# The router's first layer on VectorE, from a row passed through DRAM

**Profile.** How to read it: one execution, slowest core, us unless ns; L and a number is a source line. 1 busy time by engine, 2 the same in 40 slices (tenths; PEclk the granted TensorE clock), 3 DMA queues, 4 the chain that set the end, 5 groups by cost and what they waited for, 6 DMA issues and landing times.

```text
span 425.8 us, 6528 instructions
## 1 busy us (share of the span) xinstructions
PE 421.3 (99%) x1979; PEld 350.5 (82%) x1979; DVE 354.7 (83%) x633; ACT 288.9 (68%) x531; POOL 11.5 (3%) x22
## 2 busy tenths in 40 slices
PE   8999999999999999999999999999999999999997
PEld 5888888888888888888888888888888888889897
DVE  4987889898988989788888898879889896689883
ACT  5566586667868776676777978678687765676530
POOL 2700000000000000000000000000000000000000
PEclk9999999999999999999999999999999999999999
DMA  8512831212111120211112012611111002205353
GB/s 255 168 62 62 170 115 49 76 37 64 50 52 49 49 76 27 72 51 49 51 50 74 26 49 75 149 64 50 52 48 50 2 25 99 75 0 113 92 180 125
DMA packets 47410, 31.76 MB, mean 75 GB/s; under 512 B 20272, under 2 KB 45616, under 8 KB 47376
## 3 DMA queue, kind: packets, MB, share of 16 engines
q1 hardware_dynamic: 46288, 30.29, 24.7%
q0 software_dynamic: 512, 0.66, 0.6%
q10 hardware_dynamic: 576, 0.40, 0.3%
HBM read 27.15 MB, written 4.19 MB: 74 GB/s over the span
## 4 chain that ended last, share of the span: by engine, by line
PE 98%; DMA 1%; ACT 1%; DVE 0%; issue 0%
PE turn L1187 64%; PE acc L1187 32%; DMA logit<-in_cond_dram 1%; ACT L576 0%; PE acc L1357 0%; PE turn L1378 0%; ACT xT_hi L678 0%; ACT prob L669 0%; PE turn L1386 0%; PE turn L1379 0%; PE turn L1383 0%; PE turn L1387 0%; PE turn L1390 0%; DVE xo L1123 0%; PE acc L1287 0%; PE turn L1287 0%
## 5 line engine op out<-in xcount | busy, mean ns | idle before, releaser
L1187 PE MATMUL turn<-xT_hi,w_lo 128*128 128x512 f32 (+1 forms) x368 | 140.1, 381 | 0.0
L1187 PE MATMUL turn<-xT_hi,w_hi 128*128 128x512 f32 (+1 forms) x368 | 139.8, 380 | 0.0
L1187 PE MATMUL turn<-xT_lo,w_hi 128*128 128x512 f32 (+1 forms) x368 | 139.8, 380 | 0.0
L872 DVE TENSOR_TENSOR h_lo<-h,h_hi 128x512 fp32r<-128x512 f32 x96 | 66.5, 693 | 35.5 <-ACT h_hi L631 35.2
L1187 PEld LDWEIGHTS turn<-xT_hi,w_lo 128*128 128x128 f32 x368 | 69.2, 188 | 13.5 <-DVE kept L923 0.3
L1187 PEld LDWEIGHTS turn<-xT_hi,w_hi 128*128 128x128 f32 x368 | 69.2, 188 | 13.1
L1187 PEld LDWEIGHTS turn<-xT_lo,w_hi 128*128 128x128 f32 x368 | 69.2, 188 | 13.0
L1187 PE MATMUL acc<-h_hi,w_lo 128*128 128x512 f32 x192 | 75.0, 390 | 0.0
L1187 PE MATMUL acc<-h_hi,w_hi 128*128 128x512 f32 x192 | 74.7, 389 | 0.0
L1187 PE MATMUL acc<-h_lo,w_hi 128*128 128x512 f32 x192 | 74.7, 389 | 0.0
L631 ACT ACTIVATE h_hi<-h 128x512 fp32r<-128x512 f32 x96 | 60.4, 629 | 7.8 <-DVE h L862 7.8
(11 more groups left out here) (166 smaller groups left out, 466.7 us busy)
## 6 DMA issues: line engine op xcount, KB each, us to landing
w_raw<-n_L_cond_skill_gate_dram SPq DMA_DIRECT2D x16, 256.0 KB, 2.9
w_raw<-in_L_cond_skill_up_dram SPq DMA_DIRECT2D x16, 256.0 KB, 2.9
w_raw<-n_L_cond_skill_down_dram SPq DMA_DIRECT2D x16, 256.0 KB, 2.7
w_raw<-_L_cond_shared_down_dram SPq DMA_DIRECT2D x8, 256.0 KB, 3.0
w_raw<-_L_cond_shared_gate_dram SPq DMA_DIRECT2D x7, 256.0 KB, 3.3
w_raw<-in_L_cond_shared_up_dram SPq DMA_DIRECT2D x7, 256.0 KB, 3.0
out_dram<-xo SPq DMA_DIRECT2D x7, 256.0 KB, 3.1
xo<-in_x_dram SPq DMA_DIRECT2D x3, 512.0 KB, 5.2
```

The lines of the kernel that those rows point to most:

```text
L872: ve.tensor_tensor(h_lo[:, m % RING, :], h32[:, m % 2, :], h_hi[:, m % RING, :].bitcast(fp32), ALU.subtract).then_inc(h_split, 1)
L1187: ins = pe.matmul(o, l, r, start=start and i == 0, stop=stop and i == len(passes) - 1, skip_group_check=True)
```

**Old kernel.**

| what | value |
|---|---|
| time, median of 3 | 428.2 us |
| the profiled execution | 427.56 us, span 425.8 us |
| TensorE busy | 421.3 us, 99% of the span |
| VectorE busy | 354.7 us, 83% |
| ScalarE busy | 288.9 us, 68% |
| GpSimd busy | 11.5 us, 3% |
| chain that ended last | TensorE 98%, DMA 1%, ScalarE 1% |
| TensorE's waits in the whole span | 1.2 + 0.4 + 0.2 us |
| start to start of 512-column matmuls, 235.31 to 235.54 | 0.23 us |
| granted TensorE clock | 9 of 10 or more in every slice |

**Reference program.**

```
c    = moe(x, cond_8)                      # 2 x 1024 x 256: shared expert + the 2 best of 8
last = c[:, -1, :]                         # last token of each batch, 256 numbers
logits = gelu(last @ Wp1 + bp1) @ Wp2 + bp2    # Wp1 256 x 128, Wp2 128 x 8; exact gelu
sel  = argmax(softmax(logits))
h    = gelu(c @ W1[sel] + b1[sel])         # 256 x 512
out  = (h @ W2[sel] + b2[sel]) @ Wo + bo
y    = x + c + 0.3 * out
```

**Change tried.** Wp1 is loaded in blocks of 32 x 32 and turned by one VectorE transpose, into the part of w2_t that is free then. When the last token's column is copied, 256 single numbers are stored to a row in DRAM and loaded back onto all 128 partitions (spread_last): by GpSimd's queue for batch 0, by SyncE's for batch 1. VectorE multiplies the turned Wp1 by that row and sums along it (router_hidden), and ScalarE's Gelu reads the sum. The one-column matmuls and the copy of their result are gone. turn_wo moves from pair SWITCH + 10 to pair 19, and batch 1's router_out comes one inner product later.

```diff
--- before.py
+++ after.py
@@ -128,7 +128,7 @@
         wo_lo = sb("wo_lo", [P, KH, H], fp32r)
         ident = sb("ident", [P, P])
         zeros = sb("zeros", [P, HALF], mybir.dt.bfloat16)
-        wp1 = sb("wp1", [P, KH, P])
+        wp1_t = sb("wp1_t", [P, H])
         wp2 = sb("wp2", [P, E])
         bp1_c = sb("bp1_c", [P, 1])
         bp2_r = sb("bp2_r", [1, E])
@@ -144,7 +144,7 @@
         wmix = sb("wmix", [P, B, TOP_K])
         gain = sb("gain", [P, B * STEPS])
         nav = sb("nav", [P, 1])
-        nav_sum = sb("nav_sum", [P, 1])
+        nav_sum = sb("nav_sum", [P, B])
         table_seed = sb("table_seed", [P, 8])
         rl = sb("rl", [1, E])
         rtop = sb("rtop", [1, 8])
@@ -157,6 +157,7 @@
 
         b_kept, e_kept, up1, gate1 = (kept[:, n, :] for n in range(4))
         x01 = w2_t[:, 0:HALF]
+        wp1_q = w2_t[:, HALF:HALF + H]
         x_sum = {XT1: c32[:, 0, 0, :], XV2: c32[:, 0, 1, :], XV3: c32[:, 1, 0, :], XV4: c32[:, 1, 1, :]}
 
 
@@ -187,6 +188,10 @@
         def c_blocks(b, t):
             return c_all(b)[:, t, :, :].rearrange("p k n -> p (k n)")
 
+        def c_row(b):
+
+            return wo_q[:, b * H:(b + 1) * H]
+
         def as_c(w):
             return w[0][:, 0:4, :].rearrange("p (t k) n -> p t k n", t=2)
 
@@ -210,6 +215,7 @@
             return hf(xT_lo, h_lo, w_lo, b, t)
 
         c_turns = nc.dram_tensor("c_turns", (B, 2, P, KH * HALF), fp32, kind="Internal").ap()
+        c_last = nc.dram_tensor("c_last", (B, H), fp32, kind="Internal").ap()
         acc = ctx.enter_context(nc.psum_tensor("acc", [P, 2, KH, HALF], fp32))
         turn = ctx.enter_context(nc.psum_tensor("turn", [P, 4, HALF], fp32))
         BANK_A, BANK_B, BANK_D = (0, 3), 2, 1
@@ -281,7 +287,10 @@
         c_rows_loaded = [sem(f"c_rows_loaded{t}") for t in range(2)]
         c_added = sem("c_added")
         nav_done = sem("nav_done")
-        nav_copied = sem("nav_copied")
+        wp1_loaded = sem("wp1_loaded")
+        wp1_turned = sem("wp1_turned")
+        c_last_stored = [sem(f"c_last_stored{b}") for b in range(B)]
+        c_row_loaded = [sem(f"c_row_loaded{b}") for b in range(B)]
         nav_gelu = sem("nav_gelu")
         rlogit_done = sem("rlogit_done")
         rneg_done = sem("rneg_done")
@@ -315,6 +324,15 @@
         def wait_apart(eng, semaphore, value):
             eng.wait_ge(semaphore, value)
             eng.sem_inc(waited_apart, 1)
+
+        def spread_last(eng, b):
+
+            for k in range(KH):
+                eng.wait_ge(c_copied[k], 2 * b + 1)
+            eng.dma_start(c_last[b].rearrange("(k p) -> p k", p=P), c_all(b)[:, 1, :, HALF - 1]
+                          ).then_inc(c_last_stored[b], 16)
+            eng.wait_ge(c_last_stored[b], 16)
+            eng.dma_start(c_row(b), c_last[b].partition_broadcast(P)).then_inc(c_row_loaded[b], 16)
 
         def load_x_tile(eng, i):
             eng.dma_start(xo[:, 0, TH + i, :], x_v[0, :, TH + i, :]).then_inc(x_tile_loaded[i], 16)
@@ -444,6 +462,7 @@
                             load_expert(0)
             turn_rows(0, 1)
             turn_rows(0, 0)
+            spread_last(sp, 1)
             load_expert(1)
             for b in range(B):
                 turn_rows(1, 1 - b)
@@ -463,7 +482,9 @@
             pool.wait_ge(x_loaded[0], 16)
             pool.dma_start(wo_raw[:, :, :], Wo.rearrange("(k p) n -> p k n", p=P)).then_inc(wo_loaded, 16)
             pool.dma_start(bo_c[:, :], bo.rearrange("(k p) -> p k", p=P)).then_inc(bo_loaded, 16)
-            pool.dma_start(wp1[:, :, :], Wp1.rearrange("(k p) n -> p k n", p=P)).then_inc(router_loaded, 16)
+            for g in range(GROUPS):
+                pool.dma_start(wp1_q[g * QB:(g + 1) * QB, :].rearrange("j (r i) -> j r i", i=QB),
+                               in_blocks(Wp1, 0, g)).then_inc(wp1_loaded, 16)
             pool.dma_start(wp2[:, :], Wp2).then_inc(router_loaded, 16)
             pool.dma_start(bp1_c[:, :], bp1.rearrange("(p o) -> p o", o=1)).then_inc(router_loaded, 16)
             pool.dma_start(bp2_r[:, :], bp2.rearrange("(o n) -> o n", o=1)).then_inc(router_loaded, 16)
@@ -476,6 +497,8 @@
             pool.wait_ge(wo_step, 1)
             pool.tensor_tensor(wo_lo[:, :, :], wo_raw[:, :, :], wo_hi[:, :, :].bitcast(fp32),
                                ALU.subtract).then_inc(wo_split, 1)
+            pool.wait_ge(wo_turned, 1)
+            spread_last(pool, 0)
 
         @block.scalar
         def _(sc):
@@ -564,9 +587,11 @@
                     sc.activation(apart[:, k], c_all(b)[:, t, k, :].rearrange("p (i q n) -> p i q n", q=GROUPS, n=QB), ACT.Identity,
                                   bias=c_bias[:, k:k + 1]).then_inc(c_biased, 1)
 
-            def router_gelu(b, source):
+            def router_gelu(b):
                 sc.wait_ge(nav_done, b + 1)
-                sc.activation(nav[:, :], source, ACT.Gelu, bias=bp1_c[:, :]).then_inc(nav_gelu, 1)
+                if b:
+                    sc.wait_ge(rlogit_done, b)
+                sc.activation(nav[:, :], nav_sum[:, b:b + 1], ACT.Gelu, bias=bp1_c[:, :]).then_inc(nav_gelu, 1)
 
             def router_exp(b):
                 sc.wait_ge(rneg_done, b + 1)
@@ -588,9 +613,6 @@
                     t = (5 - k) // 2
                     round_c(0, t, 0)
                     round_c(0, t, 1)
-                if n == NAV:
-                    sc.wait_ge(nav_done, 1)
-                    sc.activation(nav_sum[:, :], turn[:, BANK_A[(n + 1) % 2], 0:1], ACT.Copy).then_inc(nav_copied, 1)
                 if k in (13, 15):
                     round_f(0, k - 13)
                     round_f(0, k - 12)
@@ -600,10 +622,9 @@
             def table_of_router(n):
 
                 if n == NAV:
-                    sc.wait_ge(router_loaded, 64)
+                    sc.wait_ge(router_loaded, 48)
                     load_table(ACT.Gelu, 0)
-                    sc.wait_ge(nav_copied, 1)
-                    router_gelu(0, nav_sum[:, :])
+                    router_gelu(0)
                 if n == LOGITS + 1:
                     load_table(ACT.Exp, 2)
                     router_exp(0)
@@ -726,7 +747,7 @@
                 inner(0, 2)
                 inner(0, 3)
                 if b == 0:
-                    router_gelu(1, acc[:, 1, 0, 0:1])
+                    router_gelu(1)
                     load_table(ACT.Exp, 6)
                     router_exp(1)
                     load_table(ACT.Gelu, 7)
@@ -887,14 +908,18 @@
                 elif 8 <= k < 16:
                     x1_lo(k - 8)
                 k = n - SWITCH
+                if n == 18:
+                    turn_wp1()
+                if n == 19:
+                    turn_wo()
                 if k == 1:
                     take_moe(0, 0)
+                if k == 3:
+                    router_hidden(0)
                 if 4 <= k < 8:
                     rest_moe(0, (7 - k) // 2, k % 2)
                 if k == 9:
                     router_choice(0)
-                if k == 10:
-                    turn_wo()
                 if k in (12, 13):
                     turn_w2(0, k - 12)
                 if k in (14, 15):
@@ -945,6 +970,8 @@
                 ve.wait_ge(f_loaded[1], 16 * KH * GROUPS * (b + 1))
                 if b:
                     ve.wait_ge(f_split[1], KH * b)
+                else:
+                    ve.wait_ge(wp1_turned, 1)
                 ve.transpose(w2_t[:, m * F:(m + 1) * F], f_raw[:, KH * F + m * F:KH * F + (m + 1) * F]
                              ).then_inc(w2_turned, 1)
 
@@ -986,6 +1013,8 @@
                 ve.wait_ge(b2_loaded, 16 * b + 16)
                 if b or m:
                     ve.wait_ge(b2o_done, KH * b + m)
+                if m == 0:
+                    ve.wait_ge(nav_done, b + 1)
                 ve.scalar_tensor_tensor(b2_terms[:, :], wo_t[:, m * H:(m + 1) * H], MIX, b2_row[:, :],
                                         ALU.mult, ALU.mult, accum_out=b2o_m[:, m:m + 1]).then_inc(b2o_done, 1)
                 if m:
@@ -994,6 +1023,19 @@
                         ve.wait_ge(c_biased, 2 * KH * b)
                     ve.scalar_tensor_tensor(c_bias[:, :], bo_c[:, :], MIX, b2o_m[:, :], ALU.mult, ALU.add
                                             ).then_inc(c_bias_done, 1)
+
+            def turn_wp1():
+                ve.wait_ge(wp1_loaded, 16 * GROUPS)
+                ve.transpose(wp1_t[:, :], wp1_q).then_inc(wp1_turned, 1)
+
+            def router_hidden(b):
+
+                ve.wait_ge(wp1_turned, 1)
+                ve.wait_ge(c_row_loaded[b], 16)
+                if b:
+                    ve.wait_ge(b2o_done, KH * b)
+                ve.scalar_tensor_tensor(b2_terms[:, :], wp1_t[:, :], 1.0, c_row(b), ALU.mult, ALU.mult,
+                                        accum_out=nav_sum[:, b:b + 1]).then_inc(nav_done, 1)
 
             def router_logits(b, source):
                 ve.wait_ge(rlogit_done, b + 1)
@@ -1136,6 +1178,7 @@
                 inner(0, 2)
                 inner(0, 3)
```

(27 more changed lines are left out.)

**Estimate beforehand.** TensorE was taken to bound the kernel. From 428.2 us, 0.46 saved at batch 0's router and 2.7 lost at batch 1's gave 428.2 - 0.46 + 2.7 = 430.4 us, range 429.2 to 432.2.

**After the run.** The edit cost 1.8% of the run time.

The changed kernel takes 435.69 us (median of 6 runs, 435.12 to 436.21), the kernel before 427.99 us beside it (6 runs). The ratio is 1.0179, 95% interval 1.0169 to 1.0189: 7.7 us slower. The profiled execution took 435.12 us, its span is 433.3 us against 425.8.

A forecast was written before the change was run, and what follows sets the result against it.

The forecast's parts named there:

- a stall of TensorE at batch 1's router: Batch 1's router: TensorE waits for the later Gelu, then for VectorE's split of the folded weights; final products 2.7 us later.
- the durations of the two transfers: Batch 1's row through DRAM: the store estimated at 2.1 us, the load spread over all partitions at 2.8 us.
- A second slip: Batch 1's row: SyncE stores it once the copy of the last tokens is done, at 374.82 + 0.68 = 375.50 us.
- The Gelu was forecast 3.2 us later: Batch 1's router: Gelu starts at 375.50 + 2.1 + 2.8 + 0.5 = 380.9 us instead of 377.69.
- TensorE had no room for a stall: Whole kernel: chain of waits is 98% TensorE, so a stall given to it reaches the end in full.
- VectorE's product: Batch 1's router, after the row is loaded: the product with its sum needs about 0.5 us on VectorE.
- About 0.5 us of slack: Before TensorE's final products: 0.2 us of slack behind the folded weights' split, about 0.3 us where TensorE took the logits late.
- the matmuls that are gone: Batch 0's router: removing the one-column group saves 0.46 us; batch 1's 0.46 us lies inside the shift.
- Batch 0's row, counted at nothing: Batch 0's router: the row has several microseconds to travel, Wp1's turn delays no TensorE work, the load is small; no cost.

**Why the prediction was wrong.**

The forecast was slower by 2.4 us, 430.4 us with a range up to 432.2; 7.7 us were measured. The direction held, and so did the mechanism, a stall of TensorE at batch 1's router while its row passes through DRAM; the size of the stall did not.

**The main cause: the store of batch 1's last token.** It writes 256 numbers of 4 bytes side by side in DRAM, and landed after 7.46 us. In the trace the DMA engines handle its packets between about 373.5 and 373.8 us; the rest, until 380.20, is waiting for completion, while VectorE stands idle for 6.16 us and TensorE for 6.17. With the same numbers written 128 bytes apart, the store landed in 3.2 us and the kernel took 429.85 us; with 256 pieces of 128 bytes, 3.3 us and 429.16 us; as one piece of 1 KB, the load behind it could be issued after 1.1 us, and the kernel took 429.34 us. With no round trip at all it took 429.51 us. So neither DRAM nor the number of pieces costs the store its extra time, but small writes next to each other. Why neighbours are slow inside the chip no run here shows. From the copy of the last token to TensorE's final products (its first with the folded weights W2 Wo) the changed kernel takes 21.68 us, and the one with the numbers apart 15.65. The 6.03 us between them are 4.3 of the store, 1.3 of the load behind it (4.56 us against 3.22, but from another source, so its cause is not shown) and 0.4 of TensorE's slower clock. The kernels without the round trip, in one piece, in pieces of 128 bytes and apart hand VectorE another row than the last token's: they time the transfers and are no usable routers.

**The step that failed: the durations of the two transfers.** The row of batch 1 passes through DRAM by a store and a load. The forecast took 2.1 us for the store, from a store of 256 KB, and 2.8 for the load. They measured 7.46 and 4.56, 7.1 us more together. The row it borrowed from is the same direction on the same queue, but its pieces are 2 KB each. The rows that the forecast drew on held no store of single 4-byte numbers into DRAM, and the range should have been wider on that side for it. In the Trainium skill, "DMA: Bandwidth & Descriptors", section on the anatomy of one DMA (it tells of DMAs issued by GpSimd), the fixed cost is about 2 us and most of it is the receipt of the write, which can take surprisingly long when the target is HBM. The trace of this store, issued by SyncE, agrees on where the time is, after the packets, but not on 2 us: it is 6.3 us here.

**A second slip, which hid part of the first.** The forecast let the store start when the copy that ends at 375.50 us is done. That copy belongs to the other half of the tokens; the one with the last token ended at 372.94, and the store was issued at 372.74 in the somewhat earlier kernel after. The start was 375.50 - 372.74 = 2.8 us too late in the sum. The Gelu was forecast 3.2 us later and came 7.64 us later: 7.1 us more of transfers less 2.8, which is 7.5 and so within 0.2 us. The slip also hid VectorE's own order. From 372.74 us, the forecast's 4.9 us of transfers would have put the row in place at about 377.6, ahead of VectorE, which with the row at hand comes to the product at 378.77. The sum would then have been an estimated 428.2 - 0.46 + 1.2 = 428.9 us, where the 1.2 is what the stretch from the copy to the final products gains with no transfer at all (15.03 us against 13.84). So the 430.4 us, wrong as they are, lie as near as they do by an error in the other direction.

**What held.** TensorE had no room for a stall: the Gelu's 7.64 us became 7.57 us at the final products and 7.5 us in the span. VectorE's product takes 0.45 us against about 0.5 forecast. About 0.5 us of slack between the Gelu and the final products was there (8.41 us before, 7.93 in the kernels with little or no stall). At batch 0's router the matmuls that are gone gave back 0.46 us, and with the change for batch 0 alone the kernel took 427.62 us beside 427.94 before.

**Batch 0's row, counted at nothing.** Its store and load took 9.0 and 5.1 us in the changed kernel. The row was there at 212.9 us and is first used at 214.1, so that step held, but with little to spare: in other kernels with the same part for batch 0 the store took 9.4 to 9.8 us and the load 5.6 to 7.0. VectorE waited for the row in five of seven traces, up to 1.4 us, and TensorE 0.3 and 0.4 us behind it in two. And two weight loads issued while that store was under way landed in 11.3 and 10.5 us instead of 2.6 and 2.7, which here nothing waited for.

**What was not foreseen: the clock, which mattered little.** Behind the wait the granted clock was 0.53 over 5.4 us, mostly its lower level of 1.2 GHz, and the 24 matmuls of W2 by Wo took 5.05 us instead of 2.89. That looks like 2.2 us of loss. It cost 0.41 (8.34 us from the Gelu to the final products, against 7.93 in other kernels with the product on VectorE): the final products need VectorE's split too, ready at 393.21 us, and start at 393.67. In "TensorE: Matmul & The Clock Gate", part 1 on the clock gate, the Trainium skill gives the gate two levels only, half and full. The windows of 0.50 between 385 and 389 us and 1.00 from 391 on agree.

**Even without any transfer the move loses.** Batch 1's router is on the critical path. TensorE made the first layer in 0.5 us as soon as it came to it, while VectorE has the splits of two tiles in front of it: its product started at 378.77 us where TensorE's matmuls had started at 376.91. Hence most of the 1.5 us that remain with the row at hand (429.51 us, median); the trace of one such execution, 428.71 us, shows 1.1 of them and the rest is open. In these runs the only gain is the 0.46 us at batch 0's router.

**What to carry to other kernels.**

Before a row is turned through DRAM, look for a transfer in the trace with the same size of piece and the same layout on the DRAM side: the KB of a transfer say little. If single numbers must be stored, writing them apart or in wider pieces made the store fast here (3.2 and 3.3 us), but no run loaded the right row back from such a layout; keep anything that waits for them off the critical path. Look too at what else the DMA engines carry meanwhile. When a slow clock shows behind a stall, compare the whole stretch up to the next joint wait of all engines before its cost is added to the sum.

**What the runs showed of the hardware.**

- A store of 256 adjacent 4-byte numbers to DRAM landed in 7.46 us on SyncE's queue (8.3 in another run) and in 9.0 to 9.8 us on GpSimd's; 128 bytes apart in 3.2 us; as pieces of 128 bytes in 3.3 us. In the adjacent case the packets were done within about 1.1 us of issue.
- Two loads of 256 KB issued on SyncE's queue 1.0 and 3.3 us after GpSimd's store of that kind landed in 11.3 and 10.5 us; in the kernel before, without the store, in 2.6 and 2.7 us. Whether the neighbours or GpSimd's queue cause it no run separates.
- The spread load of the row behind it took 4.56 and 5.0 us, and 3.0 us when the same 1 KB of the same buffer had been written in one piece. In the slow case its first packets ran 2.1 us after its issue. Whether the store before causes this was not tried apart.
- TensorE's clock fell behind 6.2 us without matmuls: 0.53 over the next 5.4 us, then 1.00. With 2.3 us without matmuls behind 5 us of matmuls of zeros it fell too, but later: 1.00 up to 389 us, then 0.63 and 0.52.
